# Expert rows scattered by (choice, token) and read back plainly, with a ring of eight gathered tiles

## Chip, cores and metric

One core of a Trainium2 chip runs the whole kernel. The metric is device time in microseconds for one execution; three executions were timed, and one more was profiled.

## What is computed

Two transformer-like layers over 2 sequences of 512 tokens with 256 channels. Layer 0 is an RWKV mixer followed by a mixture of experts; layer 1 is a convolution with a gated recurrence, followed by a gated feed-forward with a Hadamard transform. The change lies in the expert part of layer 0, which is cut here to:

```python
scores = sigmoid(xf @ w_router)                      # 1024 tokens, 32 experts
topk_idx = top 6 of (scores + corr_bias), within the best 4 of 8 groups
eo = einsum('etm,emh->eth', silu(g) * u, down_w)      # g, u: the token's products with gate_w, up_w
routed = sum over the 6 chosen experts of score * eo
x = x + gb * (routed + shared)                       # shared: an expert that every token visits
```

The kernel computes only the chosen (token, expert) pairs. The other parts of the layers follow the usual formulas and are the same in both kernels.

## The kernel before

Each engine (PE, DVE, ACT, POOL for GpSimd, SP) has its own program, written out by hand in the order in which it runs; semaphores tie them together. The order of the code is the order of the work, and an engine that waits holds up everything behind it in its own program.

**Routing.** DVE ranks every (token, choice) pair within its expert and gives it a slot. The slots are filled expert by expert in tiles of 128, which makes 56 tiles here (14 groups of four, of which 12 are certain before the routing is known). For each slot PE then finds the token number: 48 small products of one-hot matrices that add up to `gidx`, one column of 128 token numbers per tile.

**Tile loop.** POOL's `gather` (L1154) waits until PE has transposed the tile four places earlier (`tx_done`), copies a column of `gidx` to `tile_idx` (L1160), waits for that copy, and gathers 128 token rows from `h2_dram` into one of four places `xg` (L1163). PE transposes the tile (`tx`, L634), multiplies by the expert's gate and up weights (`gate_up`, L641), transposes the hidden values (L649) and multiplies by the down weights (`down`, L657). ACT copies the transposed tile and takes the silu (L957, L962). DVE multiplies (L1499), copies the transposed hidden values (L1494) and copies the result to one of two places `yt` (`copy_y`, L1505), after waiting until the earlier result in that place has been stored. SP stores each result as 128 rows of `y_dram`, in the order of the slots (`store`, L424 to L427). Rows of groups that are not run are filled once beforehand (L436).

**Loads behind the loop.** After 48 tiles SP issues the convolution weights (L444, L446) and goes on with the stores of the last eight tiles. After the last tile it issues the weights of layer 1's modulation and the saved residual (L455, L458), then waits for the first tokens' expert rows before the next weights.

**Read-back.** When all stores have landed, POOL's `pick` (L1186) gathers, for each block of 128 tokens and each of the six choices, 128 rows of `y_dram` at the slots in `pidx` (L1192), into one of four places `yg`: 48 indirect DMAs. DVE's `combine` (L1563) multiplies each by its score and adds it to the shared expert's result (L1571), scales the sum (L1574), adds it to the residual (L1578) and takes statistics for the next normalisation (L1254). Blocks 0 to 3 are needed before layer 1's first sequence can be normalised, transposed (PE L519) and convolved; blocks 4 to 7 before the second. Meanwhile PE computes the shared expert of the second sequence (L580, L588) and layer 1's modulation (L499, L509), which `mod_cols` on DVE takes over (L1239).

The two lines in which the order of POOL's work is set:

```python
pool.wait_ge(tx_done, 4 * q + (r - 3))                 # gather, four places
pool.wait_ge(comb_done, t - YG + 1)                    # pick, four places
```

Of the kernel before, what the change touches and what calls it, by code (L numbers as in the profile page):

```python
# [32 lines left out]
P = 128  # L33
# [18 lines left out]
TAIL = 3  # L52
SURE_QUADS = B * S * TOPK // (4 * P)
# [31 lines left out]
def two_layers(nc, x_in, small, consts, wmod0, wmod1, w_rvk, w_out, w_router, corr_bias,  # L85
# [4 lines left out]
    y_dram = nc.dram_tensor("y_dram", (SLOT_TILES * P, C), F32, kind="Internal").ap()  # L90

    with ExitStack() as ctx:
        def sb(name, shape, dt=F32):
            return ctx.enter_context(nc.sbuf_tensor(name, shape, dt))
# [61 lines left out]
        xg = [tile_mem[:, o + i * C:o + (i + 1) * C] for i in range(4)]; o += 4 * C  # L156
        xgT = [tile_mem[:, o + i * C:o + (i + 1) * C] for i in range(2)]; o += 2 * C
# [3 lines left out]
        yt = [tile_mem[:, o + i * C:o + (i + 1) * C] for i in range(2)]; o += 2 * C  # L161
# [50 lines left out]
        gidx = sb("gidx", [P, SLOT_TILES + 1], U32)  # L212
        last_quad = sb("last_quad", [1, 1], I32)
        tile_idx = [sb(f"tile_idx{i}", [P, 1], U32) for i in range(4)]
# [77 lines left out]
        y_filled = sem("y_filled")  # L292
# [5 lines left out]
        xg_in = [sem(f"xg_in{i}") for i in range(4)]  # L298
        y_out = [sem(f"y_out{i}") for i in range(2)]
        yg_in = [[sem(f"yg_in{i}_{half}") for half in range(2)] for i in range(YG)]  # L300
# [29 lines left out]
        gidx_ready = sem("gidx_ready")  # L330
# [5 lines left out]
        tile_idx_ready, gathers_begun = sem("tile_idx_ready"), sem("gathers_begun")  # L336
# [40 lines left out]
        def _(sp_):  # L377
# [46 lines left out]
            def store(j, r):  # L424
                sp_.wait_ge(y_ready, j + 1)
                dst = y_dram.rearrange("(j p) c -> j p c", p=P)[bass.ds(j, 1), :, :]
                sp_.dma_start(dst.rearrange("a p c -> p (a c)"), yt[r % 2]).then_inc(y_out[r % 2], 16)  # L427

            last_q = load_last(sp_)

            with sp_.Fori(SURE_QUADS, QUADS) as q:
                with sp_.If(q <= last_q):
                    sp_.sem_inc(y_filled, 16)
                with sp_.Else():
                    dst = y_dram.rearrange("(q r p) c -> q p r c", r=4, p=P)[bass.ds(q, 1), :, :, :]
                    sp_.dma_start(dst.rearrange("a p r c -> p (a r) c"),  # L436
                                  con[:, 0:C].unsqueeze(1).to_broadcast([P, 4, C])).then_inc(y_filled, 16)
            with sp_.Fori(0, SURE_QUADS) as q:
                for r in range(4):
                    store(4 * q + r, r)  # L440


# [4 lines left out]
            with sp_.Fori(SURE_QUADS, QUADS) as q:  # L447
                with sp_.If(q <= last_q):
                    for r in range(4):
                        store(4 * q + r, r)  # L450


# [6 lines left out]
            sp_.wait_ge(yg_in[0][1], 16 * TOPK // 2)  # L459
# [6 lines left out]
            for i in range(2):  # L466
                sp_.wait_ge(y_out[i], 32 * last_q + 32)
# [21 lines left out]
        def _(pe):  # L489
# [140 lines left out]
            def tx(q, r):  # L630

                pe.wait_ge(xg_in[r], 16 * (q + 1))
                for c in range(CT):
                    mm = pe.transpose(bank[r % 2][:, c * P:(c + 1) * P], xg[r][:, c * P:(c + 1) * P], ident)  # L634
                mm.then_inc(tx_done, 1)
# [32 lines left out]
            def quad(q, first=False):  # L668


                pe.load(regs[0:4], eoff[0:1, bass.ds(4 * q, 4)])
                e_prev, e_next = blocks(0), blocks(1)
                for r in range(4):
                    e_now = e_next
                    if r == 1:
                        pe.load(regs[4], eoff[0:1, bass.ds(4 * q + 4, 1)])
                    tx(*near(q, r, 1))
# [17 lines left out]
            quad(0, first=True)  # L695
            with pe.Fori(1, SURE_QUADS) as q:
                quad(q)
            with pe.Fori(0, (QUADS + 1 - SURE_QUADS) // TAIL) as g:
                with pe.If(TAIL * g + SURE_QUADS <= last_q + 1):
                    with pe.Fori(0, TAIL) as i:  # L700
                        q = TAIL * g + i + SURE_QUADS
                        with pe.If(q <= last_q):
                            quad(q)
                        with pe.If(q == last_q + 1):
                            pe.load(regs[4], eoff[0:1, bass.ds(4 * q, 1)])
                            e = blocks(4)
                            th(*near(q, 0, -1))
                            down(*near(q, 0, -1), e)
                    pe.nop()

# [151 lines left out]
        def _(act):  # L862
# [120 lines left out]
            for i in range(2):  # L983
                act.wait_ge(y_out[i], 32 * last_q + 32)
# [127 lines left out]
        def _(pool):  # L1112
# [42 lines left out]
            def gather(q, r):  # L1155

                if not early(q, r, 4):
                    pool.wait_ge(tx_done, 4 * q + (r - 3))
# [3 lines left out]
                pool.sem_inc(gathers_begun, 1)  # L1162
                pool.indirect_dma_start(out=xg[r], out_offset=None, in_=h2_dram,  # L1163
                                        in_offset=bass.IndirectOffsetOnAxis(ap=tile_idx[r][:, :], axis=0))\
                    .then_inc(xg_in[r], 16)
# [4 lines left out]
            for r in range(4):  # L1170
                gather(0, r)
            last_q = load_last(pool)
            with pool.Fori(1, SURE_QUADS) as q:
                for r in range(4):
                    gather(q, r)
            with pool.Fori(SURE_QUADS, QUADS) as q:
                with pool.If(q <= last_q):
                    for r in range(4):
                        gather(q, r)
            gather(*near(last_q, 3, 1))  # L1180


            for i in range(2):
                pool.wait_ge(y_out[i], 32 * last_q + 32)
            pool.sem_inc(gathers_begun, 1)
            pool.wait_ge(y_filled, 16 * (QUADS - SURE_QUADS))  # L1186

            def pick(t, choices=range(TOPK)):
                if t >= YG:
                    pool.wait_ge(comb_done, t - YG + 1)  # L1190
                for k in choices:
                    pool.indirect_dma_start(out=yg[t % YG][:, k, :], out_offset=None, in_=y_dram,  # L1192
                                            in_offset=bass.IndirectOffsetOnAxis(ap=pidx[:, t, k:k + 1].bitcast(U32), axis=0))\
                        .then_inc(yg_in[t % YG][k // (TOPK // 2)], 16)

            pick(0)
            pick(1)
            for t in range(2, TB):
                pick(t)
            pick(TB, range(TOPK // 2))  # L1200
# [8 lines left out]
            inverse_root(4)  # L1209
            pick(TB, range(TOPK // 2, TOPK))  # L1210
            for t in range(TB + 1, NT):
                pick(t)
            for n in range(5, 8):
                inverse_root(n)
# [3 lines left out]
        def _(dve):  # L1218
# [12 lines left out]
            step(dve.tensor_copy(iota16[:, :], con[:, K_IOTA:K_IOTA + P]))  # L1231
# [244 lines left out]
            for t in range(NT):  # L1476
                if t + 2 < NT:
                    onehots_j(t + 2)
                for k in range(TOPK):
                    if n >= OS:  # L1480
                        dve.wait_ge(onehot_used, n - OS + 1)
                    ts_(onehot_s[:, n % OS, :], iota16[:, :], pflt[:, 1, t, k:k + 1], None, ALU.is_equal)\
                        .then_inc(onehot_ready, 1)
                    n += 1
            dve.wait_ge(onehot_used, n)
            dve.tensor_copy(gidx[:, :], bank[1][:, 128:128 + SLOT_TILES + 1]).then_inc(gidx_ready, 1)  # L1486
# [14 lines left out]
            def copy_y(q, r):  # L1501
                dve.wait_ge(dn_done, 4 * q + (r + 1))
                if not early(q, r, 2):
                    dve.wait_ge(y_out[r % 2], 16 * (2 * q + r // 2))
                dve.tensor_copy(yt[r % 2], bank[6 + r % 2][:, 0:C]).then_inc(y_ready, 1)  # L1505
# [57 lines left out]
            def combine(*ts):  # L1563

                dve.wait_ge(shy_ready, ts[-1] // TB + 1)
                for k in range(TOPK):
                    for t in ts:
                        acc = shared_y[:, t, :]
                        if k % (TOPK // 2) == 0:
                            dve.wait_ge(yg_in[t % YG][k // (TOPK // 2)], 16 * TOPK // 2 * (t // YG + 1))  # L1570
# [203 lines left out]
def _lay_out(i):  # L1774
# [12 lines left out]
    small[:, P_TOK:P_TOK + NT] = np.arange(NT * P, dtype=f).reshape(NT, P).T  # L1787
# [47 lines left out]
```

## Time and profile before

| | |
|---|---|
| median of 3 runs | 532.5 us (530.9 to 532.84) |
| profiled execution | 532.38 us |
| its span, first to last instruction | 530.6 us |
| PE busy | 417.7 us (79%) |
| DVE busy | 324.4 us (61%) |
| ACT busy | 174.0 us (33%) |
| POOL busy | 155.2 us (29%) |
| mean granted PE clock | 0.885 |

Between the span and the execution's own time lie 1.8 us. The busy shares are averages over stages with different limits: the mixer, the routing, the tile loop from about 138 to 296 us, the read-back, and layer 1 to the end.

### The profile page before, as it was taken

Reading aid. Unit: us, or ns where it says so; the run is one execution under the profiler, and the core shown is the slowest. Engines: PE = TensorE matmul, PEld = TensorE weight load, DVE = VectorE, ACT = ScalarE, POOL = GpSimd, SP = SyncE. Lnnn points to the kernel's source line nnn. Section 1 sums busy time; section 2 is a strip of 40 time slices with the busy share of each in tenths; the row PEclk is TensorE's granted clock in tenths of the full one; section 3 lists DMA queues with packets and bytes.
Section 4 is the critical chain, followed back from the end, with each engine's and each line's share of the span. In section 5 each row is a group of like instructions: output and inputs, shape, how many; then the busy total and the mean of one; then the engine's idle time right before and its main releaser. Section 6 shows DMA issues by size and latency. Waiting matters only on the chain. (4 is left out here: it accounts for less than half of the span.)

```text
span 530.6 us, 6555 instructions
## 1 busy us (share of the span) xinstructions
PE 417.7 (79%) x1819; PEld 297.0 (56%) x1820; DVE 324.4 (61%) x725; ACT 174.0 (33%) x310; POOL 155.2 (29%) x201
## 2 busy tenths in 40 slices
PE   3992403598599999999997896289499799799995
PEld 0340302455377777777765334167268667589785
DVE  3599999879344444444433646474766885855541
ACT  2232210223222222222221320463279329722330
POOL 0076410100354444444430477577200000000000
PEclk9997655769789999999998797579889899899998
DMA  8696600099233333333371396123320000000101
GB/s 287 203 381 187 204 21 39 5 380 397 97 100 107 100 108 108 101 108 106 103 230 48 128 335 192 33 80 99 110 99 1 2 0 0 1 0 1 41 1 40
DMA packets 27160, 60.78 MB, mean 115 GB/s; under 512 B 3968, under 2 KB 18304, under 8 KB 26148
## 3 DMA queue, kind: packets, MB, share of 16 engines
q1 hardware_dynamic: 22100, 46.77, 25.4%
q0 software_dynamic: 5040, 13.77, 8.6%
q8 instruction: 10, 0.16, 0.1%
q14 instruction: 10, 0.08, 0.0%
HBM read 46.87 MB, written 13.66 MB: 114 GB/s over the span
## 5 line engine op out<-in xcount | busy, mean ns | idle before, releaser
L641 PE MATMUL bank<-arena,tile_mem 128*128 x224 | 77.5, 470 | 0.0
L1163 POOL DMA_INDIRECT tile_mem<-h_dram,tile_idx x57 | 55.6, 976 | 45.0 <-POOL tile_idx L1160 41.9
L657 PE MATMUL bank<-arena,tile_mem 88*128 x224 | 58.7, 384 | 5.0 <-DVE tile_mem L1494 5.0
L1192 POOL DMA_INDIRECT arena<-y_dram,pidx x48 | 51.6, 1074 | 35.9 <-DMA y_dram<-tile_mem 21.7
L1499 DVE TENSOR_TENSOR tile_mem<-tile_mem,bank 128x176 f32<-128x176 f32 x56 | 18.9, 337 | 69.4 <-ACT tile_mem L962 69.4
L657 PEld LDWEIGHTS bank<-arena,tile_mem 88*128 88x128 f32 x224 | 42.7, 192 | 20.4 <-issue 7.5
L740 PE MATMUL bank<-x_r,f_r 128*128 128x512 f32 x192 | 47.7, 409 | 4.3 <-DVE arena L1674 3.3
L1121 POOL TENSOR_TENSOR rstd<-ve,mhalf 128x4 f32<-128x4 f32 x8 | 8.2, 1019 | 146.5 <-DVE ve L1267 146.5
L641 PEld LDWEIGHTS bank<-arena,tile_mem 128*128 128x128 f32 x224 | 39.4, 196 | 12.4 <-issue 1.0
L740 PEld LDWEIGHTS bank<-x_r,f_r 128*128 128x128 f32 x192 | 37.3, 196 | 13.6 <-DVE arena L1674 3.7
L526 PE MATMUL bank<-arena,hT 128*128 128x256 f32 x32 | 13.2, 599 | 38.8 <-DVE hT L1345 38.8
L740 PE MATMUL bank<-conv_r 128*128 128x512 f32 (+1 forms) x168 | 40.4, 395 | 1.7 <-ACT conv_r L1019 1.3
L957 ACT ACTIVATE tile_mem<-bank 128x256 f32<-128x256 f32 x57 | 21.9, 384 | 56.6 <-PE bank L634 54.9
L962 ACT ACTIVATE tile_mem<-bank 128x176 f32<-128x176 f32 x56 | 17.8, 317 | 59.7 <-PE bank L641 56.7
L1505 DVE COPY tile_mem<-bank 128x256 f32<-128x256 f32 x56 | 23.8, 425 | 22.1 <-issue 12.4
L740 PEld LDWEIGHTS bank<-conv_r 128*128 128x128 f32 (+1 forms) x168 | 28.5, 170 | 12.7 <-issue 2.9
L526 PEld LDWEIGHTS bank<-arena,hT 128*128 128x128 f32 x32 | 10.0, 321 | 42.4 <-DVE hT L1345 24.3
L1571 DVE SCALAR_TENSOR_TENSOR norm<-arena,wk,norm 128x256 f32<-128x256 f32 x48 | 21.7, 483 | 16.3 <-DMA arena<-y_dram,pidx 15.5
L1160 POOL COPY tile_idx<-gidx 128x1 uint32 (+1 forms) x57 | 10.4, 183 | 64.5 <-DVE gidx L1486 36.5
L634 PE MATMUL bank<-con,tile_mem 128*128 128x128 f32 x114 | 23.1, 285 | 6.5 <-DMA tile_mem<-h_dram,tile_idx 5.8
L580 PE MATMUL bank<-hT,sh_mem 128*128 128x512 f32 (+1 forms) x48 | 27.2, 731 | 1.2 <-DVE tile_mem L1505 1.2
L519 PE MATMUL bank<-con,norm 128*128 128x128 f32 x64 | 11.2, 332 | 17.7 <-DVE norm L1273 16.9
(236 smaller groups left out, 757.2 us busy)
## 6 DMA issues: line engine op xcount, KB each, us to landing
y_dram<-tile_mem SPq DMA_DIRECT2D x56, 128.0 KB
arena<-w_gu SPq DMA_DIRECT2D x3, 2112.0 KB, 12.8
arena<-w_dn SPq DMA_DIRECT2D x4, 1408.0 KB
arena<-w_gu SPq DMA_DIRECT2D x2, 2464.0 KB, 15.7
y_dram<-con SPq DMA_DIRECT2D x6, 512.0 KB, 6.7
arena<-w_f SPq DMA_DIRECT2D x6, 512.0 KB, 6.4
arena<-w_conv SPq DMA_DIRECT2D x5, 320.0 KB
arena<-wmod SPq DMA_DIRECT2D x3, 512.0 KB, 8.1
```

The lines of the kernel that those rows point to most:

```text
L526: mm = pe.matmul(bank[banks[t // 2]][:, (t % 2) * C:(t % 2 + 1) * C], src(k, t), w[0:rows[k], k, :], start=(k == 0), stop=(k == ks - 1))
L580: mm = pe.matmul(bank[2 + 2 * m + h][0:SH_ROWS[m], :], shgu[:, k, c0:c0 + SH_ROWS[m]], hT[:, k, b * S:(b + 1) * S], start=(k == 0), stop=( ...
L634: mm = pe.transpose(bank[r % 2][:, c * P:(c + 1) * P], xg[r][:, c * P:(c + 1) * P], ident)
L641: mm = pe.matmul(bank[2 + r % 2][:, 0:2 * M], xgT[r % 2][:, k * P:(k + 1) * P], gu[:, bass.ds(e[k], 2 * M)], start=(k == 0), stop=(k == CT ...
L657: mm = pe.matmul(bank[6 + r % 2][:, 0:C], hidT[r % 2][:, k * P:(k + 1) * P], dn[:, bass.ds(e[2 + k], C)], start=(k == 0), stop=(k == 1))
L740: mm = pe.matmul(dst, lhs, rhs, start=(i == 0 and k == 0), stop=(i == 2 and k == len(w[0]) - 1), skip_group_check=len(groups) > 1)
L957: act.activation(xgT[r % 2], bank[r % 2][:, 0:C], ACT.Copy).then_inc(xgT_ready, 1)
L1163: pool.indirect_dma_start(out=xg[r], out_offset=None, in_=h2_dram, in_offset=bass.IndirectOffsetOnAxis(ap=tile_idx[r][:, :], axis=0))\
L1192: pool.indirect_dma_start(out=yg[t % YG][:, k, :], out_offset=None, in_=y_dram, in_offset=bass.IndirectOffsetOnAxis(ap=pidx[:, t, k:k + 1] ...
L1499: tt(hid[r % 2], sil[r % 2], bank[2 + r % 2][:, M:2 * M], ALU.mult).then_inc(hid_ready, 1)
L1505: dve.tensor_copy(yt[r % 2], bank[6 + r % 2][:, 0:C]).then_inc(y_ready, 1)
L1571: last = step(stt(acc, yg[t % YG][:, k, :], wk[:, t, k:k + 1], acc, ALU.mult, ALU.add))
```

## The change

`y_dram` now has a row for each (choice, token): row (k + 1)·1024 + token for choice k, and 1024 rows ahead of them for slots that hold no token. The one-hot values carry the choice as a power of two, and the token numbers are counted from 1024, so that the summed 32-bit number holds the choice in its exponent and the token in its mantissa. Two shifts and masks on DVE give `gidx` (the token) and `didx` (the row). POOL's program issues, in order, the first eight gathers, and then for each tile one gather and one scatter of the result eight tiles earlier. SP stores no results and fills no rows; it reads six rows per token back with one plain DMA for each block of 128 tokens. The copy of the index to `tile_idx` and the wait for it are gone. `xg` has eight places and `yt` four. PE's loop body holds two groups of four instead of one.

```diff
+RING = 8
-    y_dram = nc.dram_tensor("y_dram", (SLOT_TILES * P, C), F32, kind="Internal").ap()
+    y_dram = nc.dram_tensor("y_dram", ((TOPK + 1) * B * S, C), F32, kind="Internal").ap()
...
+        xg += [tile_mem[:, TW - (i + 1) * C:TW - i * C] for i in range(2)]
+        xg += [hT[:, 0, i * C:(i + 1) * C] for i in range(2)]
-        yt = [tile_mem[:, o + i * C:o + (i + 1) * C] for i in range(2)]; o += 2 * C
+        yt = [norm[:, TB + r, :] for r in range(4)]
...
-            def store(j, r):
-                sp_.wait_ge(y_ready, j + 1)
...
+            def pick(t):
+                src = y_dram.rearrange("(k t p) c -> t p k c", k=TOPK + 1, p=P)[t, :, 1:TOPK + 1, :]
+                sp_.dma_start(yg[t % YG], src).then_inc(yg_in[t % YG], 16)
+            for i in range(4):
+                sp_.wait_ge(y_out[i], 16 * last_q + 16)
+            for t in range(YG):
+                pick(t)
             for k in range(0, HT, 4):
                 sp_.dma_start(f2w[:, k:k + 4, :], w_f2[:, k:k + 4, :]).then_inc(f2_in, 16)
...
+            for t in range(YG, NT):
+                sp_.wait_ge(comb_done, t - YG + 1)
+                pick(t)
...
-                pool.tensor_copy(tile_idx[r][:, :], gidx[:, bass.ds(4 * q + r, 1)]).then_inc(tile_idx_ready, 1)
-                pool.wait_ge(tile_idx_ready, 4 * q + (r + 1))
...
+            def gather(j):
+                if j >= RING:
+                    pool.wait_ge(tx_done, j - RING + 1)
+                pool.indirect_dma_start(out=xg[j % RING], out_offset=None, in_=h2_dram,
+                                        in_offset=bass.IndirectOffsetOnAxis(ap=gidx[:, j:j + 1].bitcast(U32), axis=0))\
+                    .then_inc(xg_in[j % RING], 16)
+            def scatter(j):
+                pool.wait_ge(y_ready, j + 1)
+                pool.indirect_dma_start(out=y_dram, out_offset=bass.IndirectOffsetOnAxis(
+                    ap=didx[:, j:j + 1].bitcast(U32), axis=0), in_=yt[j % 4], in_offset=None)\
+                    .then_inc(y_out[j % 4], 16)
...
+            for j in range(RING, sure + 1):
+                gather(j)
+                scatter(j - RING)
...
+            step(ts_(drow, bits, 13, 8 * B * S - 1, ALU.arith_shift_right, ALU.bitwise_and))
+            settle()
+            tt(didx[:, :], didx[:, :], drow, ALU.max).then_inc(didx_ready, 1)
...
-                if not early(q, r, 2):
-                    dve.wait_ge(y_out[r % 2], 16 * (2 * q + r // 2))
+                if not early(q, r, 4):
+                    dve.wait_ge(y_out[r], 16 * q)
```

How the order of instructions moves is shown at three places. In the names, `h_dram` is `h2_dram`, `wmod` and `w_f` are weights of layer 1, `x_dram` the saved residual, and ISA and REGISTER_ALU are register work.

POOL, inside the tile loop, one tile before:

```order
L1160 ISA [waits tx_done]
L1160 COPY tile_idx<-gidx 128x1
L1161 REGISTER_ALU
L1163 DMA tile_mem<-h_dram,tile_idx 128x256 [waits tile_idx_ready]
L1158 REGISTER_ALU
```

POOL, the start of the tile loop and its first pair, now:

```order
L1158 DMA tile_mem<-h_dram,gidx 128x256 [waits shy_done,h2_out,gidx_ready]
L1158 DMA tile_mem<-h_dram,gidx 128x256 x5
L1158 DMA hT<-h_dram,gidx 128x256 x2
L373 TENSOR_LOAD last_quad [waits quads_ready]
L373 ISA x2
L1158 DMA tile_mem<-h_dram,gidx 128x256 [waits tx_done,didx_ready]
L1165 DMA y_dram<-norm,didx 7168x256 [waits y_ready]
```

The index copy and its wait have gone, eight gathers stand in a row, and behind each later gather stands a scatter that waits for DVE's copy of a result.

POOL, behind the tile loop, before:

```order
L1184 ISA
L1192 DMA arena<-y_dram,pidx 128x256 [waits y_out0,y_out1,y_filled]
L1192 DMA arena<-y_dram,pidx 128x256 x23
L1192 DMA arena<-y_dram,pidx 128x256 [waits comb_done]
L1192 DMA arena<-y_dram,pidx 128x256 x2
L1206 CAST conv_r<-par 128x3 [waits shy_done]
```

All of these indirect reads have gone from POOL; the small casts follow the last scatter directly.

SP, behind the last tile, before and then now:

```order
L455 DMA arena<-wmod 128x1536 [waits dn_done]
L455 DMA arena<-wmod 128x1536
L458 DMA arena<-x_dram 128x1024 x2
L461 DMA arena<-w_f 128x1024 [waits yg_in0_1]
L461 DMA arena<-w_f 128x1024
L462 DMA arena<-w 128x768
L464 DMA mod_dram<-arena 2x1536 [waits modrow_ready]
```

```order
L433 DMA arena<-wmod 128x1536 [waits dn_done]
L433 DMA arena<-wmod 128x1536
L436 DMA arena<-x_dram 128x1024 x2
L444 ISA
L441 DMA arena<-y_dram 128x6x256 [waits y_out2,y_out3,y_out1,y_out0]
L441 DMA arena<-y_dram 128x6x256 x3
L448 DMA arena<-w_f 128x1024 x2
L449 DMA arena<-w 128x768
L451 DMA mod_dram<-arena 2x1536 [waits modrow_ready]
L441 DMA arena<-y_dram 128x6x256 [waits comb_done,mod_out1]
L441 DMA arena<-y_dram 128x6x256 [waits comb_done] x3
L458 DMA tile_mem<-mod_dram 128x256 x2
```

Four plain reads of 768 KB each stand between the residual and the weights that followed it, and four more, each behind a wait for `combine`, ahead of layer 1's modulation rows and, behind those, its gate weights.

## Rows read from the trace of the kernel before

**Rows 1.** The page, its costliest groups: gate/up matmuls and the indirect reads that follow the loop.

```profile
L641 PE MATMUL bank<-arena,tile_mem 128*128 x224 | 77.5, 470 | 0.0
...
L1192 POOL DMA_INDIRECT arena<-y_dram,pidx x48 | 51.6, 1074 | 35.9 <-DMA y_dram<-tile_mem 21.7
```

**Rows 2.** Stages: tile loop, shared expert with reads begun, then reads and first normalisation.

```profile
151.00:265.00 114.00, 114.00 (x549) 86.81 (x547) 52.05 (x138) 32.12 (x92) 53.66 (x93) 1.00 0.34 106
...
296.00:310.00 14.00, 13.56 (x24) 5.35 (x24) 9.77 (x22) 5.28 (x5) 9.23 (x9) 0.77 0.68 248
310.00:345.00 35.00, 19.15 (x60) 9.80 (x60) 18.17 (x50) 7.95 (x15) 23.49 (x33) 0.73 0.50 158
```

**Rows 3.** Timeline, tile loop: start us, us, engine, line, operation; idle before, and releaser.

```profile
232.60 0.39 PE L634 MATMUL bank<-con,tile_mem 128*128 128x128 f32 x2
...
234.12 0.97 POOL L1163 DMA_INDIRECT tile_mem<-h_dram,tile_idx  x1 [0.79 <-POOL tile_idx L1160]
...
235.09 0.38 PE L634 MATMUL bank<-con,tile_mem 128*128 128x128 f32 x2
```

**Rows 4.** Timeline, where the tile loop starts.

```profile
138.64 1.22 POOL L1163 DMA_INDIRECT tile_mem<-h_dram,tile_idx  x1 [0.91 <-POOL tile_idx L1160]
...
140.86 0.97 POOL L1163 DMA_INDIRECT tile_mem<-h_dram,tile_idx  x1 [0.80 <-POOL tile_idx L1160]
...
143.72 0.69 PE L634 MATMUL bank<-con,tile_mem 128*128 128x128 f32 x2 [1.34 <-DMA tile_mem<-h_dram,tile_idx]
```

**Rows 5.** Timeline, the stall while convolution weights load, and the loop's last copy.

```profile
269.77 2.33 SPq L446 DMA_DIRECT2D arena<-w_conv  x5
...
276.51 1.35 PE L641 MATMUL bank<-arena,tile_mem 128*128 x4
...
280.42 0.42 DVE L1505 COPY tile_mem<-bank 128x256 f32<-128x256 f32 x1 [5.00 <-DMA y_dram<-tile_mem]
...
281.89 2.07 PE L657 MATMUL bank<-arena,tile_mem 88*128 x4 [4.03 <-DVE tile_mem L1494]
...
287.45 1.35 PE L641 MATMUL bank<-arena,tile_mem 128*128 x4
...
295.22 0.42 DVE L1505 COPY tile_mem<-bank 128x256 f32<-128x256 f32 x1 [1.53 <-PE bank L657]
```

**Rows 6.** Timeline of GpSimd alone, the reads behind the loop.

```profile
302.91 0.95 POOL L1192 DMA_INDIRECT arena<-y_dram,pidx  x1 [0.30 <-issue]
...
346.51 3.09 POOL L1192 DMA_INDIRECT arena<-y_dram,pidx  x1 [0.30 <-issue]
```

**Rows 7.** Timeline, from the shared expert's last product to the first transposes of layer 1.

```profile
309.99 0.68 DVE L1421 TENSOR_TENSOR tile_mem<-tile_mem,bank 96x512 f32<-96x512 f32 x1 [2.06 <-PE bank L580]
...
321.36 0.66 PE L509 MATMUL bank<-con,arena 2*128 2x2 f32 x8
...
322.17 0.75 DVE L1254 BATCH_NORM_STATS2 stats<-arena 128x6 f32<-128x256 f32 x2
...
337.04 0.16 DVE L1239 COPY modcol<-bank 128x4 f32<-128x4 f32 x1 [6.51 <-remote]
...
337.33 3.11 DVE L1571 SCALAR_TENSOR_TENSOR norm<-arena,wk,norm 128x256 f32<-128x256 f32 x6
...
341.46 0.43 DVE L1254 BATCH_NORM_STATS2 stats<-arena 128x6 f32<-128x256 f32 x1
```

**Rows 8.** Timeline, from those transposes to those of the second sequence.

```profile
345.41 1.97 PE L519 MATMUL bank<-con,norm 128*128 128x128 f32 x8 [7.54 <-DVE norm L1273]
...
371.41 2.47 DVE L1571 SCALAR_TENSOR_TENSOR norm<-arena,wk,norm 128x256 f32<-128x256 f32 x6 [5.81 <-DMA arena<-y_dram,pidx]
...
375.46 2.07 DVE L1571 SCALAR_TENSOR_TENSOR norm<-arena,wk,norm 128x256 f32<-128x256 f32 x5 [1.59 <-DMA arena<-y_dram,pidx]
...
375.88 0.62 PE L740 MATMUL bank<-h1l,conv_r 128*64 128x512 f32 x2
...
382.95 1.97 PE L519 MATMUL bank<-con,norm 128*128 128x128 f32 x8 [6.45 <-DVE norm L1273]
```

More of the change, by code:

```diff
@@ L297, in two_layers @@
         h2_out, x1_out, x1_in = sem("h2_out"), sem("x1_out"), sem("x1_in")
[L298 to L300 removed]
+        xg_in = [sem(f"xg_in{i}") for i in range(RING)]
+        y_out = [sem(f"y_out{i}") for i in range(4)]
+        yg_in = [sem(f"yg_in{i}") for i in range(YG)]
         wm1_in, w1_in, conv_in, gate_in, w2_in, f13_in, f2_in, out_out = [sem(n) for n in (
@@ L666, in blocks, with quad @@
                 return [pe.snap(e * GUW + k * 2 * M) for k in range(CT)] + [pe.snap(e * DNW + k * C) for k in range(2)]
-            def quad(q, first=False):
+            def quad(g, half, first=False):
+                q = 2 * g + half
                 pe.load(regs[0:4], eoff[0:1, bass.ds(4 * q, 4)])
@@ L676, in quad @@
                         pe.load(regs[4], eoff[0:1, bass.ds(4 * q + 4, 1)])
-                    tx(*near(q, r, 1))
+                    tx(g, 4 * half + r + 1)
                     if not (first and r == 0):
@@ L694, in _, with last_tile @@
             tx(0, 0)
[L695 to L708, printed above, removed]
+            quad(0, 0, first=True)
+            quad(0, 1)
+            with pe.Fori(1, SURE_QUADS // 2) as g:
+                quad(g, 0)
+                quad(g, 1)
+            def last_tile(q):
+                pe.load(regs[4], eoff[0:1, bass.ds(4 * q, 1)])
+                e = blocks(4)
+                th(*near(q, 0, -1))
+                down(*near(q, 0, -1), e)
+            with pe.Fori(SURE_QUADS // 2, QUADS // 2) as g:
+                with pe.If(2 * g <= last_q + 1):
+                    with pe.If(2 * g <= last_q):
+                        quad(g, 0)
+                    with pe.If(2 * g == last_q + 1):
+                        last_tile(2 * g)
+                    with pe.If(2 * g + 1 <= last_q):
+                        quad(g, 1)
+                    with pe.If(2 * g == last_q):
+                        last_tile(2 * g + 1)
                     pe.nop()
+            with pe.If(last_q >= QUADS - 1):
+                last_tile(QUADS)
             pe.wait_ge(y_ready, 4 * last_q + 4)
@@ L981, in weight_high @@
                 act.activation(h, whole, ACT.Copy).then_inc(done, 1)
-            for i in range(2):
-                act.wait_ge(y_out[i], 32 * last_q + 32)
+            for i in range(4):
+                act.wait_ge(y_out[i], 16 * last_q + 16)
             weight_high(w1h, w1w, (w1_in, 16), w1_high)
@@ L1169, in _ @@
             pool.wait_ge(shy_done, 1)
-            for r in range(4):
-                gather(0, r)
+            for j in range(RING):
+                gather(j)
             last_q = load_last(pool)
[L1173 to L1200, printed above, removed]
+            pool.wait_ge(didx_ready, 1)
+            sure = 4 * SURE_QUADS
+            for j in range(RING, sure + 1):
+                gather(j)
+                scatter(j - RING)
+            for q in range(SURE_QUADS, QUADS + 1):
+                if q < QUADS:
+                    with pool.If(last_q >= q):
+                        for r in range(1, 5):
+                            gather(4 * q + r)
+                            scatter(4 * q + r - RING)
+                with pool.If(last_q == q - 1):
+                    for j in range(4 * q + 1 - RING, 4 * q):
+                        scatter(j)
             pool.wait_ge(shy_done, 2)
@@ L1208, in _ @@
             pool.wait_ge(pads_ready, 1)
[L1209 to L1213, printed above, removed]
+            for n in range(4, 8):
                 inverse_root(n)
```

62 lines of the change are left out of this document (21 added, 41 removed).

## The prediction

> **What bounds the kernel now.** I read four views in this order: the page's costliest groups, the stages, the timeline around each wait, and the chain of waits behind the loop. The reader should see three different limits.
>
> In the tile loop PE is busy all the time at full clock, 114.00 of 114 us, with 16 DMA engines at 0.34 and POOL at 53.66 us [rows 2]. One tile starts every 2.49 us, from 232.60 to 235.09, and needs one gather of 0.97 us [rows 3]. So PE sets this stage, and a faster gather gives nothing inside it. PE's largest group, 77.5 us, has no idle time ahead of it [rows 1].
>
> There are two exceptions. At the start PE waits for the second tile, because gathers start 2.22 us apart, 138.64 to 140.86 [rows 4]. Near the end DVE waits 5.00 us for a place for a result, because SP's stores stand behind the convolution weights that it has just issued, and PE then waits 4.03 us for DVE [rows 5].
>
> Behind the loop PE is busy for only 19.15 of 35 us [rows 2]: the stage belongs to POOL's 48 indirect reads, 51.6 us of work [rows 1], one each 1.25 us (0.95 and a gap of 0.30) [rows 6]. DVE's combining waits for them, and PE waits 7.54 us and then 6.45 us for DVE's normalisations [rows 8].
>
> **The change, part by part.** I sum against the profiled execution, 532.4 us (0.1 below the median).
>
> *1. Start of the loop.* Without the index copy and its semaphore, the first gather starts about 0.8 us earlier (the wait of 0.91 and a copy of 0.20, which is 140.86 - 0.80 - 139.86, less a gap of 0.30 [rows 4, 6]). The second follows after 1.22 + 0.30 = 1.52 instead of 2.22 us. Together 1.5 us, less than what PE gives up in waiting there, so **-1.5**. DVE's extra index arithmetic lies under the first gathers, which take over 3 us to reach PE; at worst it costs 0.5. Eight places instead of four add nothing more: PE waits for a gather nowhere later.
>
> *2. POOL's new load in the loop.* POOL issues a gather and a scatter per tile. No row shows a scatter. Its lower bound is a gather without the copy, 0.97 + 0.30 = 1.27 us [rows 3, 6]; its upper bound is the dearest indirect DMA in the trace, 3.09 + 0.30 = 3.39 [rows 6]. I take 1.27, since most indirect DMAs in the trace stand within 0.03 of it and a scatter handles as many rows. A pair is then 2.54 us against PE's 2.49: over about 48 pairs POOL falls 2.4 us behind. That is covered. A result's place is needed again four tiles later, 9.96 us; the copy (0.42), the scatter (0.97) and its landing (1.9, as from the end of a gather at 141.83 to PE's start at 143.72 [rows 4]) leave 6.6 us of slack. The cover is gone when a pair exceeds 2.49 + 6.6/48 = 2.63 us, a scatter 1.36. From there each 0.1 us costs 4.8 us, since DVE's copy waits, and behind it on DVE the next tile's work, and PE behind that. **0.**
>
> *3. The stall near the end.* Results no longer queue behind SP's weights; the scatters share the DMA engines with them, and these were at 0.34. From 276.51 to 287.45 PE makes two tiles in 10.94 us [rows 5]; at 2.49 each they need 4.98. **-6.0.** The last copy then ends at 288.1 instead of 295.64 [rows 5]; call this end E.
>
> *4. From E to layer 1's first transposes.* Before: 345.41 - 295.64 = 49.8 us [rows 5, 8]. Now, along DVE:
> - until the shared expert's last product, 310.67 - 295.64 = 15.0, unchanged [rows 5, 7];
> - blocks 0 and 1: 12 multiply-adds at 0.41 (2.07 for five [rows 8]), then scale, addition and statistics, 1.45 for one block (340.44 to 341.89 [rows 7]), half more for two: 7.2;
> - blocks 2 and 3: 4.56 each without waits (337.33 to 341.89 [rows 7]), with 0.3 for the modulation: 9.4;
> - normalisation up to PE, 341.89 to 345.41: 3.5 [rows 7, 8].
>
> That is 35.1, so **-14.7**. It holds if the data are there. The last scatter has landed at about E + 3.3. SP's modulation weights and residual, 2.6 MB, are issued ahead, and at 248/0.68 = 365 GB/s [rows 2] take until E + 6.8. A plain read of 0.79 MB at 106/0.34 = 312 GB/s [rows 2] takes 2.5 us, so blocks 0 and 1 land at E + 13.7 (needed at 15.0), block 2 at 16.2 (22.2), block 3 at 18.7 (26.8). PE's modulation columns ended at 322.02 [rows 7], E + 26.4 by its rows, just before DVE wants them at 26.8. The reads have the least to spare, 1.3 us; I set 2 us aside in the range.
>
> A plain read takes six rows per token that lie 1 MiB apart. The Trainium skill, "DMA: Bandwidth & Descriptors", section "Latency and other measured facts", reports that copies whose rows lie a large power of two apart run slower, down to about half at 4 MiB. By that rule the sum would be about 4 us worse; no run here shows it so far.
>
> *5. To the second sequence's transposes.* DVE waited 5.81 + 1.59 us for reads [rows 8]. Without these its normalisation is ready at about 375.5 on the old scale, before PE ends its convolution at 376.5 [rows 8]. PE's wait of 6.45 us goes whole, **-6.4**; next in line is PE's convolution itself, 1.0 us later than DVE. Blocks 4 to 7 are read as blocks 0 to 3 are finished, long before.
>
> *6. What follows* moves with it. SP's wait for the last scatter now stands ahead of the Hadamard weights, which before waited for the first reads, and the waits for finished blocks stand ahead of the gate weights; both are issued no later after E than before by the sums above. The feed-forward weights follow the last block, as before. I cost this at nothing; the cover is that every block is combined sooner, and without it a late load would delay the stage that wants it by as much as it is late.
>
> Sum: -1.5 - 6.0 - 14.7 - 6.4 = -28.6, and 532.4 - 28.6 = **504 us**.
>
> **The rivals.**
>
> *POOL becomes the bound (slower).* If a scatter needs two gathers' time, 2.54, a pair is 3.81 us: 48 x (3.81 - 2.49) - 6.6 = 57 us lost, 561 us. It decides for slower from a scatter of 1.95 us on (48 x 0.73 - 6.6 = 28.6). For it: POOL has no idle time left in the loop, and reads of 3.09 us occur [rows 6]. Against: gathers beside DVE's copies in this loop stay at 0.97 [rows 3]. Milder, 1.4 to 1.9: 506 to 530 us.
>
> *PE's signals come late anyway.* DVE's modulation copy was released at 337.04 by something that the profile does not name [rows 7], though PE's rows end at 322.02. If the cause is not the reads, step 4 gives nothing (E + 26.4 + 15.0 + 8.4 = 49.8 us) and the time is 518. Against: the last read of blocks 0 to 3 lands just before that moment, and those reads are gone.
>
> *The strided read-back runs at half speed.* Four reads at 5 us: blocks 0 and 1 land at E + 18.7, 3.7 after they are wanted, the others nearly in time: 508 us. Against it speak the gathers and stores of single rows in the loop, 106 GB/s at a share of 0.34 [rows 2]. The rule of the Trainium skill, "DMA: Bandwidth & Descriptors", on rows a large power of two apart would lead here.
>
> *The run-ahead does not happen.* POOL's gathers stand behind scatters, so a gather leads by about six tiles, not eight. PE waits for none either way; only if the start, too, stays as it was does this cost, 1.5 us: 505.5, inside the forecast.
>
> **How the numbers follow.** A measurement of this kernel can tell about 0.5%, 2.7 us, from no change. Forecast (499 to 509, the run-ahead case and moderate lateness within): 0.62. Scatter of 1.4 to 1.9: 0.13. PE's signals late: 0.09. Half-speed read-back: 0.05. POOL bound beyond break-even: 0.09. Nothing gained for a reason not listed: 0.02. The range reaches from 499 (step 2 and 4 without any loss, and a shorter start) to 519, with the late signals and milder scatters inside; what is left out is the slower case, the last one and the dearest part of the scatters, about 0.15. Faster: 0.62 + 0.13 + 0.09 + 0.05 less 0.01 at the edge = 0.88; no change 0.03; slower 0.09.
>
> **What would show it.** Right: POOL full in the loop with pairs near 2.5 us, and PE still at 2.49 per tile; no 5 us wait of DVE for a stored result at the convolution weights; a last copy near 288; DVE's multiply-adds in layer 0 without waits for reads; first transposes of layer 1 near 323 and PE's wait before the second ones gone. Wrong: DVE's result copies waiting for scatters through the loop, with PE's period at POOL's; multiply-adds waiting for the plain reads; or a modulation copy still released long after PE's rows.

## The result, and the profile after

The changed kernel takes 541.1 us (median of 10 runs, 537.3 to 542.0), the kernel before 531.9 us (10 runs, 529.3 to 534.3): a ratio of 1.0165, 95% interval 1.0132 to 1.0198. It is 1.65% slower, and 37 us from the forecast. The profiled execution of after took 537.9 us, its span is 536.1 us. So the two profiled executions lie 5.5 us apart and the medians 9.2 us: the traces account for 5.5 us, and what the other executions of after lost beyond that no trace shows.

To see where the time went, I cut both traces at five marks: the first, eighth, 48th and last copy of a tile's result (DVE, L1505 before, L1499 after), and layer 1's first and second transposes. The first fence is the view by stretches of the kernel before. Its columns are the stretch, its length, then busy us and number of instructions of PE, PE's weight loads, DVE, ACT and POOL, then granted clock, DMA share and GB/s.

```profile
150.64:168.18 17.54, 17.54 (x87) 13.40 (x86) 8.10 (x22) 4.91 (x14) 9.06 (x15) 1.00 0.34 108
168.18:268.25 100.07, 99.82 (x482) 76.05 (x481) 45.50 (x121) 28.06 (x80) 46.09 (x80) 1.00 0.34 105
268.25:295.22 26.97, 20.96 (x89) 14.83 (x87) 8.77 (x23) 4.91 (x14) 3.46 (x6) 0.94 0.40 132
295.22:345.41 50.19, 32.72 (x85) 15.15 (x85) 28.77 (x73) 13.23 (x20) 32.88 (x42) 0.74 0.53 179
345.41:382.95 37.54, 29.25 (x116) 20.39 (x117) 25.00 (x56) 15.41 (x21) 23.35 (x21) 0.91 0.30 88
```

The same stretches of the kernel after:

```profile
148.57:172.30 23.73, 18.79 (x86) 13.00 (x84) 8.01 (x21) 4.90 (x14) 14.35 (x15) 1.00 0.28 89
172.30:303.18 130.88, 111.76 (x486) 79.73 (x486) 45.62 (x122) 27.77 (x81) 78.34 (x80) 0.95 0.25 80
303.18:323.44 20.26, 17.85 (x83) 12.85 (x82) 8.70 (x24) 4.75 (x14) 8.77 (x9) 0.99 0.47 158
323.44:359.61 36.17, 27.81 (x84) 14.11 (x84) 28.24 (x73) 13.12 (x20) 4.41 (x14) 0.88 0.84 289
359.61:389.71 30.10, 28.65 (x117) 20.57 (x118) 25.04 (x56) 14.27 (x19) 1.01 (x1) 0.92 0.21 62
```

Read the lengths against each other:

| stretch | before | after | difference | forecast (step) |
|---|---|---|---|---|
| up to the first result copy | 150.64 | 148.57 | -2.1 | -1.5 (1) |
| to the eighth | 17.54 | 23.73 | +6.2 | 0 (2) |
| to the 48th | 100.07 | 130.88 | +30.8 | 0 (2) |
| to the last | 26.97 | 20.26 | -6.7 | -6.0 (3) |
| to layer 1's first transposes | 50.19 | 36.17 | -14.0 | -14.7 (4) |
| to the second transposes | 37.54 | 30.10 | -7.4 | -6.4 (5) |
| to the end of the span | 147.65 | 146.39 | -1.3 | 0 (6) |

Everything that the change was forecast to save was saved, 31.5 us in sum. The tile loop lost 37.0 us, where the forecast had nothing. Forty tiles took 100.07 us before (2.50 each) and 130.88 us after (3.27 each). In them PE was idle for 19.12 us, and its busy time rose from 99.82 to 111.76 us at a granted clock of 0.95 instead of 1.00: at four places (from 173.0, 224.2, 251.5 and 289.1 us on), each behind waits of PE, the granted clock was 0.50 (the level of 1.2 GHz) for a while, from 224.2 to 227.6 us for instance. So part of the loss is the clock, which before, with PE busy for 99.82 of 100.07 us, stayed at 1.00 (2.4 GHz).

The page's groups of after that answer to the gather, the scatter and PE:

```profile
L646 PE MATMUL bank<-arena,tile_mem 88*128 x224 | 60.6, 393 | 21.7 <-issue 15.2
L1165 POOL DMA_INDIRECT y_dram<-norm,didx x56 | 55.3, 987 | 59.5 <-DVE norm L1499 49.8
L1158 POOL DMA_INDIRECT tile_mem<-h_dram,gidx x43 | 41.8, 973 | 49.5 <-DVE gidx L1477 36.7
L1488 DVE COPY tile_mem<-bank 88x256 f32<-88x256 f32 x56 | 23.5, 420 | 22.4 <-remote 18.2
L1565 DVE SCALAR_TENSOR_TENSOR norm<-arena,wk,norm 128x256 f32<-128x256 f32 x48 | 21.2, 479 | 0.7
```

A scatter takes 0.99 us, hardly more than a gather (0.97), and POOL waits for DVE's results, not DVE for POOL: so POOL does not bound the loop by its own time. The multiply-adds of the read-back (L1565) wait 0.7 us in all. What is new stands in DVE's copy at L1488: 18.2 us of waits that end with "remote", a release that the profile does not name. Before, this word stood once in the argument, behind the loop [rows 7].

One such wait, in the timeline of after (start, us, engine, line, operation, and in brackets idle time and releaser):

```profile
215.27 0.99 POOL L1165 DMA_INDIRECT y_dram<-norm,didx  x1 [0.52 <-issue]
...
216.56 0.97 POOL L1158 DMA_INDIRECT tile_mem<-h_dram,gidx  x1 [0.30 <-issue]
...
217.83 0.99 POOL L1165 DMA_INDIRECT y_dram<-norm,didx  x1 [0.30 <-issue]
...
219.13 0.97 POOL L1158 DMA_INDIRECT hT<-h_dram,gidx  x1 [0.31 <-issue]
...
219.47 0.38 PE L638 MATMUL bank<-con,tile_mem 128*88 128x128 f32 x2
...
219.69 1.35 PE L630 MATMUL bank<-arena,tile_mem 128*128 x4
...
220.40 0.99 POOL L1165 DMA_INDIRECT y_dram<-norm,didx  x1 [0.30 <-issue]
221.70 0.97 POOL L1158 DMA_INDIRECT hT<-h_dram,gidx  x1 [0.30 <-issue]
222.57 0.42 DVE L1488 COPY tile_mem<-bank 88x256 f32<-88x256 f32 x1 [2.70 <-remote]
...
223.24 1.15 PE L646 MATMUL bank<-arena,tile_mem 88*128 x4 [2.20 <-issue]
...
224.02 0.32 ACT L961 ACTIVATE tile_mem<-bank 128x176 f32<-128x176 f32 x1 [3.91 <-remote]
```

PE's transposes (L638) ended at 219.85, and DVE, which wants nothing else, starts on them at 222.57. PE's gate and up products (L630) ended at 221.04, and ACT starts on them at 224.02, 1.35 us after the last of POOL's indirect DMAs ended (222.67). DVE's own signal, at 222.99, reaches PE within 0.25 us. So PE did its work in time and its signals came late, while POOL issued six indirect DMAs with nothing but 0.30 us between them. PE then waits for DVE, and POOL, without results, pauses, and it begins again. Through the forty tiles this happens ten times. The signals do not all wait for POOL's pause: here DVE starts 0.10 us before POOL's last row ends, and ACT 1.45 us after DVE. They come one after the other, some while POOL still issues.

### The profile page after: what moved, and what is told of

It reads as the page before. It is cut to its first block and busy times, and to the rows that moved or that the text cites. A ratio compares the mean times of both kernels' runs of the same rounds, so it can differ in the third digit from the quotient of the medians.

```text
span 536.1 us, 5900 instructions
## 1 busy us (share of the span) xinstructions
PE 419.4 (78%) x1819; PEld 294.8 (55%) x1820; DVE 324.6 (61%) x730; ACT 173.3 (32%) x310; POOL 148.1 (28%) x152
## 5 line engine op out<-in xcount | busy, mean ns | idle before, releaser
L630 PE MATMUL bank<-arena,tile_mem 128*128 x224 | 81.2, 488 | 0.0
L646 PE MATMUL bank<-arena,tile_mem 88*128 x224 | 60.6, 393 | 21.7 <-issue 15.2
L1165 POOL DMA_INDIRECT y_dram<-norm,didx x56 | 55.3, 987 | 59.5 <-DVE norm L1499 49.8
L1158 POOL DMA_INDIRECT tile_mem<-h_dram,gidx x43 | 41.8, 973 | 49.5 <-DVE gidx L1477 36.7
L630 PEld LDWEIGHTS bank<-arena,tile_mem 128*128 128x128 f32 x224 | 40.4, 201 | 13.3 <-issue 2.3
L1499 DVE COPY norm<-bank 128x256 f32<-128x256 f32 x56 | 23.7, 424 | 25.9 <-PE bank L646 16.0
L1488 DVE COPY tile_mem<-bank 88x256 f32<-88x256 f32 x56 | 23.5, 420 | 22.4 <-remote 18.2
L638 PE MATMUL bank<-con,tile_mem 128*88 128x128 f32 x112 | 22.3, 281 | 4.9 <-DVE tile_mem L1493 3.8
L541 PE MATMUL bank<-hT,arena 128*128 128x512 f32 x48 | 21.4, 598 | 2.5 <-ACT hT L888 1.3
L1565 DVE SCALAR_TENSOR_TENSOR norm<-arena,wk,norm 128x256 f32<-128x256 f32 x48 | 21.2, 479 | 0.7
```

What stands on the lines that cost most here:

```text
L541: mm = pe.matmul(bank[2 + 3 * c + i][:, :], rvk[:, k, m0:m0 + P], hT[:, k, b * S:(b + 1) * S], start=(k == 0), stop=(k == CT - 1))
L630: mm = pe.matmul(bank[2 + r % 2][:, 0:2 * M], xgT[r % 2][:, k * P:(k + 1) * P], gu[:, bass.ds(e[k], 2 * M)], start=(k == 0), stop=(k == CT ...
L638: mm = pe.transpose(bank[4 + r % 2][0:MH, k * P:(k + 1) * P], hid[r % 2][:, k * MH:(k + 1) * MH], ident)
L646: mm = pe.matmul(bank[6 + r % 2][:, 0:C], hidT[r % 2][:, k * P:(k + 1) * P], dn[:, bass.ds(e[2 + k], C)], start=(k == 0), stop=(k == 1))
L1158: pool.indirect_dma_start(out=xg[j % RING], out_offset=None, in_=h2_dram, in_offset=bass.IndirectOffsetOnAxis(ap=gidx[:, j:j + 1].bitcast( ...
L1165: pool.indirect_dma_start(out=y_dram, out_offset=bass.IndirectOffsetOnAxis(ap=didx[:, j:j + 1].bitcast(U32), axis=0), in_=yt[j % 4], in_of ...
```

## The experiments

Twelve kernels ran, each beside the kernel before on the same chip. Ratios are to it, with 95% intervals; where two of the twelve ran on different chips, compare their ratios. A *run* of indirect DMAs means here that they follow each other on GpSimd with about 0.30 us between two, and a *break* is what lies between two runs.

### Are the scatters needed, is it PE's own loop, and does room help?

*sp_store* leaves the scatter out and lets SP store tiles in order:

```
-                scatter(j - RING)
+            sp_.dma_start(dst.rearrange("a p c -> p (a c)"), yt[r]).then_inc(y_out[r], 16)
```

> The changed kernel, but the tiles' results are stored by SP as plain blocks in tile order, so GpSimd issues only the gathers in the loop (the rows read back are then not the right ones). T1 (PE's signals are held while GpSimd issues indirect DMAs without a break; its pair of 2.57 us against the tile's 2.49 us leaves none): no break, no stalls, the loop ends near 296 us and the time is about 505 us (500 to 512). T2 (the stalls come from PE's own loop, two quads long with its loads of expert numbers): they stay, about 540 us. T3 (the scatters' writes to DRAM make the stalls, however they are spaced): as T1.

*junk_gather* puts a second gather where the scatter was:

```
-                pool.indirect_dma_start(out=y_dram, out_offset=..., in_=yt[j % 4], in_offset=None)
+                pool.indirect_dma_start(out=junk[j % 2], out_offset=None, in_=h2_dram, in_offset=...)
```

> As sp_store, but GpSimd issues a second gather, into a tile that nobody reads, where the changed kernel issues its scatter. T1: the second gather costs GpSimd the same 1.27 us, so the stalls come back, about one of 2 to 3 us in four tiles, and the time is 541 us (534 to 548). T2: 540 us, as without the second gather. T3: no scatter, no stalls, about 505 us.

*ring4* undoes the ring and PE's longer loop:

```
-RING = 8
+RING = 4
-            with pe.Fori(1, SURE_QUADS // 2) as g:
-                quad(g, 0)
-                quad(g, 1)
+            with pe.Fori(1, SURE_QUADS) as q:
+                quad(q)
```

> The changed kernel with scatters and plain read-back, but a ring of four places and PE's loop of one quad, as before the change. T1 and T3: the stalls stay, 541 us (534 to 550). T2: they go, 505 us (500 to 512).

*pace2* slows PE:

```
-                for c in range(CT):
+                for c in [*range(CT)] * 2:
```

> The changed kernel with each tile's two input transposes done twice: by their 0.11 us each a tile takes 0.22 us longer, 2.71 us, over GpSimd's pair of 2.57 us; 56 tiles make 12.3 us. T1: GpSimd gets a break in every tile, the stalls of about 30 us in sum go, and the time is 541 - 30 + 12 = 523 us (517 to 530). T2 and T3: the stalls stay and the work is added, 553 us.

Measured: sp_store 510.0 us (ratio 0.960, 0.954 to 0.966); junk_gather 548.1 (1.035, 1.027 to 1.044); ring4 550.1 (1.034, 1.028 to 1.040); pace2 537.1 (1.012, 1.006 to 1.019).

T2 falls twice: sp_store has PE's long loop and no stalls, ring4 has the short one and all of them. T3 falls with junk_gather: gathers do it as well as scatters. T1 has the direction right on three of the four, though junk_gather and ring4 end 0.1 us above the ranges that it gave (548 and 550). On pace2 it is wrong: 523 was expected. PE's period of 2.71 us was above POOL's pair, yet the trace shows runs of six indirect DMAs as before (200.88 to 208.28 us without a break), with shorter stalls. My reading is that after a stall several results are due at once, and POOL catches up without a break. So average room is not what counts.

### How much of a break?

*sp_store2* is sp_store without a block that SP wrote ahead of the first tile. *half* adds to it a scatter in every second tile, to rows that nobody reads; *three4* has `j % 4 != 3` in the same place, three of four tiles:

```
+                if j % 2 == 1:
+                    pool.wait_ge(y_ready, j + 1)
+                    pool.indirect_dma_start(out=rows_dram, out_offset=..., in_=yt[j % 4], in_offset=None)
```

*brk* is the changed kernel with a short copy behind each scatter:

```
+                pool.tensor_copy(drow[:, j:j + 1], gidx[:, j:j + 1])
```

> As sp_store, without the block that SP wrote ahead of the first tile (it held the loop up by about 5 us near 155 us). Our sum without the stalls: 504.5 us, 500 to 508, with the last result copy near 289 us and layer 1's first transposes 35 us behind it. If the read-back itself is dearer than forecast, the time stays at 510 us.

> sp_store2, and GpSimd also scatters every second tile's result to rows that nobody reads: three indirect DMAs in two tiles, 3.86 us of 4.98 us. T1a (PE's signals are held while GpSimd's own instructions follow without a break): a break of 1.1 us in two tiles, no stalls, 505 us. T1b (they are held while indirect DMAs are still on their way, 2.4 us from issue to landing): the queue empties for next to nothing in two tiles, so some stalls, 508 to 525 us. T3 (scatters as such): half of the stalls' 30 us, 520 us.

> The changed kernel with a copy of one column on GpSimd behind each scatter, 0.18 us, so that a pair takes about 2.8 us. T1a: each pair ends in a break, the stalls go and GpSimd sets the loop: 541 - 30 + 56 x 0.3 = 528 us. T1b: nothing has landed in a break this short, the stalls stay: 541 us or more, up to 550.

> As half, but three of four tiles are scattered: seven indirect DMAs in four tiles, 9.0 us of 9.96 us, with one break of about 1 us. T1a (any break in GpSimd's instructions lets PE's signals through): no stalls, 506 us, as half. T1b (they are held until what is on its way has landed, 2.4 us from issue): the queue never empties, stalls come back, 515 to 535 us.

Measured: sp_store2 509.5 us (0.958, 0.951 to 0.966); half 506.5 (0.953, 0.945 to 0.960); brk 532.3 (1.000, 0.995 to 1.005); three4 540.3 (1.015, 1.010 to 1.021).

sp_store2 came out 1.5 us above its range. Its trace shows the excess at two places. At the start it issues twelve gathers in a row, PE's signals are late twice, and from the first copy to the eighth it takes 23.1 us where half takes 19.4; the next forty tiles take 99.9 us. Behind the loop its multiply-adds wait 3.4 us for the plain reads (half 2.7, after 0.7): in sp_store2 and half, SP issues the loads that stand ahead of the reads 4.6 us after the last copy has ended, behind the last store, in after 0.5 us before that copy ends. So the wait belongs to these two kernels' stores and not to the change.

half by stretches, at the same marks as above:

```profile
148.12:167.50 19.38, 18.05 (x88) 13.42 (x87) 8.02 (x22) 4.91 (x14) 10.39 (x11) 1.00 0.41 125
167.50:267.41 99.91, 99.88 (x483) 76.11 (x481) 45.59 (x121) 28.06 (x80) 58.05 (x60) 1.00 0.43 132
267.41:287.94 20.53, 19.01 (x89) 13.47 (x86) 8.77 (x24) 4.91 (x14) 4.90 (x5) 1.00 0.57 183
287.94:325.82 37.88, 28.02 (x84) 14.14 (x84) 28.32 (x73) 13.23 (x20) 5.08 (x14) 0.86 0.81 279
325.82:356.78 30.96, 29.52 (x116) 21.18 (x117) 25.03 (x56) 14.27 (x19) 1.01 (x1) 0.89 0.22 64
```

Compare the second line with that of after. POOL issues 60 indirect DMAs in 99.91 us here and 80 in 130.88 us there, the same 0.60 and 0.61 per us. Here PE is busy for 99.88 of 99.91 us, there for 85%. So the rate does not decide either; their grouping differs. GpSimd alone in half:

```profile
208.11 0.99 POOL L1184 DMA_INDIRECT rows_dram<-norm,didx  x1 [1.63 <-DVE norm L1520]
209.40 0.97 POOL L1176 DMA_INDIRECT tile_mem<-h_dram,gidx  x1 [0.30 <-issue]
210.67 0.95 POOL L1176 DMA_INDIRECT tile_mem<-h_dram,gidx  x1 [0.30 <-issue]
212.93 0.99 POOL L1184 DMA_INDIRECT rows_dram<-norm,didx  x1 [1.31 <-DVE norm L1520]
```

And in three4:

```profile
215.34 0.99 POOL L1184 DMA_INDIRECT rows_dram<-norm,didx  x1 [4.35 <-DVE norm L1520]
216.63 0.97 POOL L1176 DMA_INDIRECT tile_mem<-h_dram,gidx  x1 [0.30 <-issue]
217.91 0.99 POOL L1184 DMA_INDIRECT rows_dram<-norm,didx  x1 [0.30 <-issue]
...
220.48 0.99 POOL L1184 DMA_INDIRECT rows_dram<-norm,didx  x1 [0.30 <-issue]
...
223.05 0.95 POOL L1176 DMA_INDIRECT tile_mem<-h_dram,gidx  x1 [0.30 <-issue]
```

half breaks for 1.3 to 1.6 us after every three, three4 issues seven in a row (215.34 to 224.00) and then waits 4.4 us for a PE that it has held up. T1a, that any break is enough, falls with three4: a break follows each run, 506 us was expected, and it takes 540. brk decides less than it was meant to. Its copy widened the gap behind a scatter only from 0.30 to 0.35 us, hardly a break, most stalls stayed (the forty tiles take 125.6 us), and 532 lies between what T1a (528) and T1b (541 or more) gave. T1b, that the queue must empty, does not fit half: the packets of the gather issued at 210.67 ran until 213.58, after the next scatter had been issued, and no signal of PE was late in the forty tiles. Its figure for three4, 515 to 535, was too low as well.

### Is it the length of the unbroken run, and is it the DMAs?

*group6* has half's six indirect DMAs in four tiles, in one run:

```
+            for j in range(RING + 1, sure + 1, 4):
+                pool.wait_ge(y_ready, j - RING + 3)
+                for i in range(j - RING, j - RING + 4):
+                    scatter(i)
+                pool.wait_ge(tx_done, j + 3 - RING + 1)
+                for i in range(j, j + 4):
+                    gather(i)
```

> half with the same six indirect DMAs in four tiles, but issued together (two scatters, then four gathers, 7.7 us) with one break of about 2.2 us behind them, where half issues three (3.9 us) and breaks for 1.3 us. If the length of the unbroken stretch decides (T1c: the first four or so do no harm, later ones hold PE's signals until about 1.3 us after the last): PE is held for some 2 to 3 us in four tiles, 530 to 545 us. If any break of 1.3 us or more is enough, or only the rate counts: 506 us.

*fill* is half with other work on GpSimd in the break:

```
+                pool.tensor_copy(cmp8[:, :, :], con[:, 0:E * G]...).then_inc(filled, 1)
                 pool.wait_ge(y_ready, j + 1)
```

> half with a copy of 256 columns on GpSimd, about 0.8 us, in each break. If it is indirect DMAs that hold PE's signals: no stalls, 506 us (504 to 509). If a busy GpSimd is enough, whatever it does: the break shrinks to about 0.5 us and the stalls come back, 530 to 545 us.

Measured: group6 532.3 us (1.002, 0.999 to 1.005); fill 507.2 us (0.953, 0.950 to 0.957). group6's GpSimd:

```profile
195.51 1.00 POOL L1184 DMA_INDIRECT rows_dram<-norm,didx  x1 [4.43 <-DVE norm L1525]
196.81 0.99 POOL L1184 DMA_INDIRECT rows_dram<-norm,didx  x1 [0.31 <-issue]
198.10 0.99 POOL L1176 DMA_INDIRECT tile_mem<-h_dram,gidx  x1 [0.30 <-issue]
199.40 0.96 POOL L1176 DMA_INDIRECT hT<-h_dram,gidx  x1 [0.30 <-issue]
200.67 0.95 POOL L1176 DMA_INDIRECT hT<-h_dram,gidx  x1 [0.30 <-issue]
201.92 0.95 POOL L1176 DMA_INDIRECT tile_mem<-h_dram,gidx  x1 [0.30 <-issue]
207.23 1.00 POOL L1184 DMA_INDIRECT rows_dram<-norm,didx  x1 [4.36 <-DVE norm L1525]
```

And behind the run, DVE and ACT in the same kernel:

```profile
204.23 0.42 DVE L1525 COPY norm<-bank 128x256 f32<-128x256 f32 x1 [2.29 <-remote]
204.28 0.38 ACT L972 ACTIVATE tile_mem<-bank 128x256 f32<-128x256 f32 x1 [2.71 <-remote]
```

The run ends at 202.87 and PE's signals come at 204.2, 1.3 us later. Each run of six has its stall, although a break of over 4 us follows it, and 26 us are lost against half with the same transfers. So the length of the unbroken run decides; 532 is at the lower end of what was expected. In fill the copy fills part of each break:

```profile
199.59 0.41 POOL L1187 COPY cmp<-con 128x256 f32<-128x256 f32 x1
201.19 1.00 POOL L1189 DMA_INDIRECT rows_dram<-norm,didx  x1 [1.19 <-DVE norm L1525]
```

It takes 0.41 us, half of what I had reckoned, so that 0.8 to 1.2 us of each break stay idle. No stall comes in the forty tiles. This speaks for the indirect DMAs and against a merely busy GpSimd, but the test is weaker than planned.

### What is left of the change without the scatters

*ring8_picks* is the kernel before with the ring, the four result tiles, PE's longer loop and the gathers that run ahead, without the index copy; *ramp_picks* lets them gain their lead slowly:

```
-                if j >= RING:
-                    pool.wait_ge(tx_done, j - RING + 1)
+                if j >= 4:
+                    pool.wait_ge(tx_done, max(j - RING + 1, -(-2 * (j - 3) // 3)))
```

> The kernel before with the ring of eight places, four result tiles and the gathers that run ahead, but with its results stored by SP and picked by GpSimd as before. Steps 1 and 3 of the prediction alone: -1.5 us and -6.0 us against the kernel before, 524.5 us (522 to 528). If the wait near the conv weights stays although the gathers run ahead: 531 us.

> ring8_picks, but the gathers gain their lead slowly: three in two tiles until they are eight ahead, in place of eight at once. If the 2.6 us by which ring8_picks' eighth tile was later than the kernel before's comes from the gathers issued without a break: 523 us (521 to 526). If not: 526 us.

Measured: ring8_picks 526.5 us (0.988, 0.979 to 0.996); ramp_picks 524.2 us (0.985, 0.981 to 0.989). In the profiles ramp_picks' eighth result is copied at 168.72 us, ring8_picks' at 170.76, so the eight gathers issued at once did cost about 2 us at the start; that the whole time differs between the two is not shown, since the intervals overlap. ramp_picks is faster than both kernels of this case, than the kernel before by 1.5% (0.981 to 0.989).

## Why the prediction was wrong

*Step 1, the start, -1.5.* Right where it was put: the first copy came 2.1 us earlier. It overlooked that eight gathers in a row are themselves a long run, part of the 6.2 us lost up to the eighth tile (ring8_picks takes 20.99 us for these tiles, ramp_picks 17.52).

*Step 2, POOL's load in the loop, 0.* **This step failed.** Its price was right: 0.99 + 0.30 = 1.29 us for a scatter where 1.27 was taken, a pair of 2.57 us, under the 2.63 at which it put the end of the cover. The cover was the wrong one. It asked only who waits for POOL, and nobody does. It did not ask what a POOL that issues without a break does to others. The runs show that PE's signals are late in and behind such a stretch, and that this cost 37.0 us in the profiled execution: in half, where no signal was late after the start, the same two stretches take 119.3 us, against 117.6 before and 154.6 in after.

*Step 3, the convolution weights, -6.0.* Measured -6.7; and with the picks kept, in ring8_picks, the last eight tiles take 291.35 - 270.66 = 20.7 us too. So the run-ahead and the results' places do it, not the scatter. There the last copy came 3.9 us earlier than before.

*Steps 4 and 5, the read-back, -14.7 and -6.4.* Measured -14.0 and -7.4. In half, where nothing is held in the loop, the last copy ends at 288.36 (E was put at 288.1). The range's 2 us for late reads were not needed in after. The reads did not run slowly: they landed 2.0 to 2.1 us apart, and from 336.5 to 342.6 us the trace has 397 GB/s, where the sum had 312; most of the 6.0 us to landing is the queue. So the rival of a half-speed read-back falls, too. The prediction made the sum about 4 us worse by the rule of the Trainium skill on rows that lie a large power of two apart ("DMA: Bandwidth & Descriptors", "Latency and other measured facts"). The multiply-adds waited 0.7 us in after, but this is no test of that rule, and the 4 us did not follow from it: the section measured a large pitch from partition to partition, and its half rate at 4 MiB, while here neighbouring partitions read rows 1 KB apart and only the six rows of one token lie 1 MiB apart.

*Step 6, 0.* Measured -1.3.

*The rivals.* POOL as the bound did not come, although the kernel is slower, as that rival had it: no copy of a result waited for its scatter. The rival of PE's late signals was put behind the loop alone, with 518 us, and there it fell: after has DVE's modulation copy at 351.44 with no wait. The argument against it held, that the reads were the cause [rows 7]: with them gone the wait is gone. That was the clue that the prediction held in its hand: beside reads of 0.95 us with gaps of 0.30 [rows 6], DVE's release came 15.0 us after PE's last row, 6.51 us of which DVE stood idle, and step 2 then put the same pattern into the loop without carrying the price along. half, at 506.5 us, lies within the range, and sp_store2, at 509.5, 0.5 us above it, for its slow start and its later reads. The rest of the sum stands: 504 with the loop undisturbed, and half, with 2.7 us of waits for reads that after does not have, comes 2.5 us above that.

## What to carry to other kernels

When an engine off the critical path is filled, ask not only who waits for it but what a gapless stream of its instructions does to the signals of others; a "remote" release in the profile is worth following before more of the same work is added. With indirect DMAs on GpSimd beside a loop that PE sets, short groups with a pause cost nothing here (three, then 1.3 us), while the same number in runs of six cost 26 us; in junk_gather some runs of four, 4.7 us long, already made signals late. A part of a change that stands alone is worth timing alone: the ring without the scatters is the faster kernel.

## What was not expected of the hardware

PE's signals to DVE and ACT are late while GpSimd issues indirect DMAs 0.30 us apart. Those that PE gives early in a run come in time: none was late in half's forty tiles, whose runs last 3.5 us. The first late one in the timeline above (L638) belongs to a product that ended 4.6 us into the run; in junk_gather, signals 4.2 us into runs of four were late. A gap of 0.4 to 0.6 us is no break: behind one, in junk_gather, a signal was late 3.3 us into the next run. In group6 they come through 1.3 to 1.4 us after the last row of a run of six ends; in after most lie between 1.4 us before that and 1.5 us after it, one behind the other. In the kernel before, the run of reads behind the loop ends at 334.31, and two signals of PE, whose rows had ended at 321.43 and 322.02, come at 336.93 and 337.02:

```profile
333.36 0.95 POOL L1192 DMA_INDIRECT arena<-y_dram,pidx  x1 [0.30 <-issue]
...
336.95 1.09 ACT L942 ACTIVATE norm<-bank 128x512 f32<-128x512 f32 x2 [20.29 <-remote]
```

PE itself is slowed beside these reads: its 16 products of L723 reach from 321.95 to 337.87, while the same 16 take 3.72 us in after, where the reads are gone. Whether that has the same cause is not shown.

Gathers and scatters do it alike (junk_gather); other work on GpSimd, as far as fill goes, does not. Signals of others pass meanwhile: before, DMAs release DVE's multiply-adds during the run, at 318.72 and 327.48, and in brk DVE's copy lets PE go on within 0.15 us while ACT waits for a product that ended at 158.36:

```profile
158.49 0.42 DVE L1489 COPY tile_mem<-bank 88x256 f32<-88x256 f32 x1 [1.02 <-PE bank L638]
...
159.06 1.13 PE L646 MATMUL bank<-arena,tile_mem 88*128 x4 [0.70 <-DVE tile_mem L1489]
...
161.30 0.32 ACT L961 ACTIVATE tile_mem<-bank 128x176 f32<-128x176 f32 x1 [2.47 <-remote]
```

Open: which path they share, and whether the number of DMAs or the time counts, were not told apart. The ends of PE's rows are modelled in the profile, so it is not shown either whether the signal alone is late or also the end of the product that it tells of. GpSimd's plain DMAs were not tried. Nor was a kernel that scatters some tiles in the loop and the rest behind it.
